# Attention and quantised product on one core: ScalarE casts the first bf16 part of turned queries and keys, and turning and splitting alternate

## The diff under test

Per piece GpSimd no longer adds the rotated halves a second time into the first bf16 part: ScalarE casts it from `rotated`, which now has a buffer for each column half. GpSimd copies the remainder into the second part, in place of a subtraction. Six operations are left, three of turning and three of splitting, and the phases of different pieces alternate (ROPE_SEQ). The stores wait for the split of their piece, and the swaps for the turn that read the same buffer. The tables say in which step the operations and casts stand. In the opening the casts of the first half stand behind the value copies, and the last two of the second half behind the copies of the maxima.

```diff
--- before.py
+++ after.py
@@ -127,11 +127,23 @@
     (2, 0): [("quant", 1)], (2, 5): [("sums", 0)], (2, 10): [("scale", 0)], (2, 11): [("quant", 2)],
     (3, 3): [("quant", 3)],
 }
-ROPE_OPS = 7
-ROPE_HALF = 4 * ROPE_OPS
-ROPE_AT = {(0, 1): [0, 1, 2, 1, 3, 3, 2, 3, 3, 2, 2, 2], (0, 2): [2, 2] + [0] * (NC - 2),
-           (1, 3): [3, 2, 2, 1, 3, 3, 3, 2, 3, 2, 3, 1]}
+
+PIECES = 4
+PHASE = 3
+ROPE_SEQ = [("turn", 0), ("turn", 1), ("split", 0), ("turn", 2), ("split", 1), ("turn", 3), ("split", 2), ("split", 3)]
+ROPE_HALF = PHASE * len(ROPE_SEQ)
+ROPE_AT = {(0, 1): [0, 1, 2, 2, 2, 3, 2, 3, 2, 3, 2, 2],
+           (1, 3): [2] * NC}
+CAST_AT = {(1, 3): (0, 0), (1, 5): (0, 1), (1, 7): (0, 2), (1, 10): (0, 3),
+           (3, 2): (1, 0), (3, 3): (1, 1), (3, 6): (1, 2), (3, 9): (1, 3)}
 assert all(sum(sum(v) for k, v in ROPE_AT.items() if k[0] == h) == ROPE_HALF for h in range(2))
+
+
+def rope_done(phase, piece):
+
+    return PHASE * (ROPE_SEQ.index((phase, piece)) + 1)
+
+
 BY_SCALAR = ("xt", "qk", "v", "mx")
 OF_NEXT, OF_LAST = ("xt", "qk", "v"), ("wo", "tq", "ff")
 PROLOGUE = ([("xt", n) for n in range(4)] + [("qk", n) for n in range(4)] + [("v", n) for n in range(4)]
@@ -222,7 +234,7 @@
         rstd = sb("rstd", [P, SB], F32)
         raw = [sb(f"raw_{z}", [P, S], F32) for z in "qk"]
         swapped = [sb(f"swapped{c}", [P, BANK], F32) for c in range(CHUNKS)]
-        rotated = sb("rotated", [P, BANK], F32)
+        rotated = [sb(f"rotated{c}", [P, BANK], F32) for c in range(CHUNKS)]
         parts = [sb(f"parts{c}", [P, 3, BANK], BF16) for c in range(CHUNKS)]
         v_all = sb("v_all", [P, SB, D], F32)
 
@@ -275,6 +287,7 @@
         side_free = sem("side_free")
         pairs_swapped = [sem(f"pairs_swapped{c}") for c in range(CHUNKS)]
         rope_step = sem("rope_step")
+        first_part = sem("first_part")
         parts_stored = [sem(f"parts_stored{c}") for c in range(CHUNKS)]
         stack_loaded = [sem(f"stack_loaded{g}") for g in range(GROUPS)]
         v_unit_ready = sem("v_unit_ready")
@@ -322,7 +335,7 @@
 
                 sp.wait_ge(side_free, emptied)
                 sp.sem_inc(passed, 1)
-                before = ROPE_HALF * (2 * n + h) + ROPE_OPS * (2 * z + c - 1)
+                before = ROPE_HALF * (2 * n + h) + (rope_done("turn", c) if z else rope_done("turn", 2 + c) - ROPE_HALF)
                 if not (isinstance(n, int) and n == 0 and h == 0 and z == 0):
                     sp.wait_ge(rope_step, before)
                     sp.sem_inc(passed, 1)
@@ -332,7 +345,7 @@
 
             def store_parts(n, h, z, c):
 
-                sp.wait_ge(rope_step, ROPE_HALF * (2 * n + h) + ROPE_OPS * (2 * z + c + 1))
+                sp.wait_ge(rope_step, ROPE_HALF * (2 * n + h) + rope_done("split", 2 * z + c))
                 dst = scratch[z][n, :, P * h:P * (h + 1), BANK * c:BANK * (c + 1)].rearrange("p r s -> r p s")
                 sp.dma_start(dst, parts[c][:, :, :]).then_inc(parts_stored[c], 16)
 
@@ -688,7 +701,7 @@
                 elif kind == "qk":
                     h, z, c = n // 4, n // 2 % 2, n % 2
 
-                    before = ROPE_HALF * (2 * element + h - 1) + 2 * ROPE_OPS * (z + 1)
+                    before = ROPE_HALF * (2 * element + h - 1) + rope_done("split", 2 * z + c)
                     if not (isinstance(element, int) and element == 0 and h == 0):
                         if positive(before):
                             act.wait_ge(rope_step, before)
@@ -711,6 +724,14 @@
                             act.dma_start(stack[0][g][STACK + a:STACK + a + 1, :, :],
                                           max_rows[GH * a:GH * (a + 1), :]).then_inc(max_rows_placed, 16)
 
+            def first_parts(n, h, p):
+
+                c, uses = p % 2, 2 * (2 * n + h) + p // 2
+                act.wait_ge(rope_step, ROPE_HALF * (2 * n + h) + rope_done("turn", p))
+                if positive(16 * uses):
+                    act.wait_ge(parts_stored[c], 16 * uses)
+                nc.scalar.activation(parts[c][:, 0, :], rotated[c][:, :], ACT.Copy).then_inc(first_part, 1)
+
             place_group = [0]
 
             def run(body):
@@ -732,11 +753,20 @@
                                 if kind in BY_SCALAR:
                                     place_group[0] = (gs + 1) % GROUPS
                                     empty(kind, n, body.use(gs, kind, n), b + 1, GROUPS * b + gs + 1)
+                        if (g, ci) in CAST_AT and body.ahead:
+                            first_parts(b + 1, *CAST_AT[g, ci])
 
             for use, (kind, n) in enumerate(PROLOGUE):
+                if (kind, n) == ("qk", 4):
+                    for p in range(PIECES):
+                        first_parts(0, 0, p)
                 empty(kind, n, use, 0, 0)
+            for p in range(2):
+                first_parts(0, 1, p)
             for n in range(2):
                 empty("mx", n, len(PROLOGUE) + n, 0, 0)
+            for p in range(2, PIECES):
+                first_parts(0, 1, p)
             run(FIRST)
             with act.Fori(1, B - 1) as b:
                 run(middle(b))
@@ -975,35 +1005,37 @@
 
             def rope(n, h, k):
 
-                piece, op = k // ROPE_OPS, k % ROPE_OPS
+                (phase, piece), op = ROPE_SEQ[k // PHASE], k % PHASE
                 z, c = piece // 2, piece % 2
-                t = ROPE_HALF * (2 * n + h) + ROPE_OPS * piece
+                half = ROPE_HALF * (2 * n + h)
+                t = half + PHASE * (k // PHASE)
                 cols = slice(BANK * c, BANK * (c + 1))
                 r, w = raw[z][:, cols], swapped[c][:, :]
                 uses = 2 * (2 * n + h) + z
-                if op == 0:
-                    pool.wait_ge(pairs_swapped[c], 32 * (uses + 1))
-                    if k == 0:
-                        pool.wait_ge(tables_loaded, 32)
-                    args = (r, r, cos_t[:, cols], ALU.mult)
+                if phase == "turn":
+                    if op == 0:
+                        pool.wait_ge(pairs_swapped[c], 32 * (uses + 1))
+                        if k == 0:
+                            pool.wait_ge(tables_loaded, 32)
+                        args = (r, r, cos_t[:, cols], ALU.mult)
+                    elif op == 1:
+                        args = (w, w, sin_t[:, cols], ALU.mult)
+                    else:
+                        pool.wait_ge(rope_step, t + 2)
+                        args = (rotated[c][:, :], r, w, ALU.add)
+                    nc.gpsimd.tensor_tensor(*args).then_inc(rope_step, 1)
                 elif op == 1:
-                    args = (w, w, sin_t[:, cols], ALU.mult)
-                elif op == 2:
-                    pool.wait_ge(rope_step, t + 2)
-                    args = (rotated[:, :], r, w, ALU.add)
-                elif op == 3:
-                    if positive(16 * uses):
-                        pool.wait_ge(parts_stored[c], 16 * uses)
-                    args = (parts[c][:, 0, :], r, w, ALU.add)
-                elif op == 4:
-                    pool.wait_ge(rope_step, t + 4)
-                    args = (r, rotated[:, :], parts[c][:, 0, :], ALU.subtract)
-                elif op == 5:
-                    args = (parts[c][:, 1, :], rotated[:, :], parts[c][:, 0, :], ALU.subtract)
+                    pool.wait_ge(rope_step, t + 1)
+                    pool.sem_inc(passed, 1)
+                    nc.gpsimd.tensor_copy(parts[c][:, 1, :], r).then_inc(rope_step, 1)
                 else:
-                    pool.wait_ge(rope_step, t + 6)
-                    args = (parts[c][:, 2, :], r, parts[c][:, 1, :], ALU.subtract)
-                nc.gpsimd.tensor_tensor(*args).then_inc(rope_step, 1)
+                    if op == 0:
+                        pool.wait_ge(first_part, PIECES * (2 * n + h) + piece + 1)
+                        args = (r, rotated[c][:, :], parts[c][:, 0, :], ALU.subtract)
+                    else:
+                        pool.wait_ge(rope_step, t + 2)
+                        args = (parts[c][:, 2, :], r, parts[c][:, 1, :], ALU.subtract)
+                    nc.gpsimd.tensor_tensor(*args).then_inc(rope_step, 1)
 
             def lay_out_values(b, g, emptied):
                 u = GROUPS * b + g
```

## The computation

```python
q, k, v = (split_heads(layernorm(x) @ W.T) for W in (Wq, Wk, Wv))   # x: (8, 1024, 256)
q, k = rope(q, pos), rope(k, pos)       # r1 = x1 cos - x2 sin, r2 = x1 sin + x2 cos
score = where(causal, q @ k.T, -inf)
x = x + (softmax(score / sqrt(16)) @ v, heads joined) @ Wo.T
y = layernorm(x)                        # rows and rhs (256 x 256) quantised to int8 by their largest value
x = x + (q8(y) @ q8(rhs)) * row_scale * column_scale
```

## The kernel as it stood

| | before |
|---|---|
| measured times, us | 1713.0, 1719.86, 1734.17; median 1719.86 |
| span of the profiled execution, us | 1724.2 |
| TensorE / VectorE busy | 1309.2 us (76%) / 1181.7 us (69%) |
| ScalarE / GpSimd busy | 792.8 us (46%) / 765.5 us (44%) |
| mean granted TensorE clock | 0.903 |
| chain that ended last, by engine | PE 45%, DVE 20%, issue 12%, DMA 8%, ACT 5%, POOL 5% |
| two operations of VectorE's L838 at 429.63 us | 0.73 us in all |
| the same two at 447.40 us, GpSimd at work on a piece | 1.68 us in all |

### One profiled run, no edit

One profiled execution on the slowest core, in us unless ns is written; L12 is line 12 of the kernel. 1 busy time (PEld: TensorE's weight loads), 2 busy tenths in 40 slices (PEclk: granted clock), 3 DMA queues, 4 the chain that ended last, 5 costly groups with the idle time before them and its releaser, 6 DMA issues.

```text
span 1724.2 us, 30732 instructions
## 1 busy us (share of the span) xinstructions
PE 1309.2 (76%) x8149; PEld 575.9 (33%) x8288; DVE 1181.7 (69%) x2175; ACT 792.8 (46%) x1793; POOL 765.5 (44%) x788
## 2 busy tenths in 40 slices
PE   5378988868778688777877877787877868789853
PEld 2123333333333233333333333333333333334222
DVE  6486657586875867767667777667777586867625
ACT  1026656435454354544445444554545445455630
POOL 4573745271823727146361555417363271821200
PEclk9689999998999898898999999899999998899975
DMA  3553444426243262513527054261724426151120
GB/s 131 102 103 51 100 86 104 87 60 117 72 81 75 77 100 84 111 48 82 87 87 120 30 112 90 68 116 36 128 56 97 87 60 117 59 112 20 42 61 25
DMA packets 105762, 141.42 MB, mean 82 GB/s; under 512 B 15344, under 2 KB 67824, under 8 KB 105584
## 3 DMA queue, kind: packets, MB, share of 16 engines
q1 hardware_dynamic: 105072, 138.73, 38.6%
q10 hardware_dynamic: 512, 0.53, 0.1%
HBM read 78.38 MB, written 34.60 MB: 66 GB/s over the span
## 4 chain that ended last, share of the span: by engine, by line
PE 45%; DVE 20%; issue 12%; DMA 8%; ACT 5%; POOL 5%; ACTq 2%; SPq 1%; another core or an unknown queue 1%; DVEq 1%; POOLq 0%
PE o_bank L524 11%; PE scores L507 11%; PE max_bank L542 8%; DVE maxima L757 6%; DMA stack_q<-max_rows 6%; PE side_bank L561 6%; ACT probs L670 4%; PE side_bank L576 3%; DVE xn L838 2%; PE max_bank L539 2%; DVE xn L851 2%; ACTq L711 2%; PE side_bank L566 2%; POOL parts L1006 1%; DVE row_amax L842 1%
## 5 line engine op out<-in xcount | busy, mean ns | idle before, releaser
L757 DVE TENSOR_REDUCE maxima<-max_bank 128x1 f32<-128x512 f32 (+4 forms) x1248 | 738.1, 642 | 399.1 <-PE max_bank L542 319.0
L670 ACT ACTIVATE probs<-scores 128x512 f32<-128x512 f32 (+3 forms) x1536 | 657.6, 497 | 552.9 <-PE scores L507 462.5
L507 PE MATMUL scores<-stack_q,stack_k 128*128 128x512 bf16 x1471 | 496.3, 348 | 122.8 <-DMA stack_q<-max_rows 60.2
L542 PE MATMUL max_bank<-stack_k,stack_q 128*128 128x512 bf16 (+3 forms) x1462 | 445.2, 341 | 69.3 <-DVE maxima L757 67.2
L1025 POOL TENSOR_SCALAR_AFFINE_SELECT probs<-probs 128x512 f32<-128x512 f32 x256 | 166.1, 649 | 689.6 <-ACT probs L670 689.5
L524 PE MATMUL o_bank<-probs,v_unit 128*32 128x512 f32 (+3 forms) x3072 | 352.6, 530 | 4.5 <-POOL probs L1025 2.3
L507 PEld LDWEIGHTS scores<-stack_q,stack_k 128*128 128x128 bf16 x1536 | 153.0, 101 | 464.8 <-ACT probs L670 211.9
L539 PE MATMUL max_bank<-mask,ident_b 128*128 128x128 bf16 (+2 forms) x736 | 186.0, 253 | 123.0 <-DVE maxima L757 101.4
L542 PEld LDWEIGHTS max_bank<-stack_k,stack_q 128*128 128x128 bf16 x1536 | 153.9, 102 | 180.2 <-DVE maxima L757 91.3
L539 PEld LDWEIGHTS max_bank<-mask,ident_b 128*128 128x128 bf16 x736 | 73.9, 100 | 198.5 <-DVE maxima L757 138.1
L524 PEld LDWEIGHTS o_bank<-probs,v_unit 128*32 128x32 f32 x3072 | 64.2, 110 | 110.5 <-issue 82.4
(11 more groups left out here) (73 smaller groups left out, 1152.1 us busy)
## 6 DMA issues: line engine op xcount, KB each, us to landing
stack_q<-q_scratch SPq DMA_DIRECT2D x192, 128.0 KB
stack_k<-k_scratch SPq DMA_DIRECT2D x192, 128.0 KB
q_scratch<-parts SPq DMA_DIRECT2D x32, 384.0 KB, 2.6
k_scratch<-parts SPq DMA_DIRECT2D x32, 384.0 KB, 2.6
xt<-x SPq DMA_DIRECT2D x8, 1024.0 KB, 5.7
swapped<-raw_q SPq DMA_DIRECT2D x64, 128.0 KB, 3.4
swapped<-raw_k SPq DMA_DIRECT2D x64, 128.0 KB, 2.2
attn<-o_raw SPq DMA_DIRECT2D x128, 64.0 KB
```

The lines of the kernel that those rows point to most:

```text
L507: nc.tensor.matmul(scores[step % RING][:, 0:w], stack[1][g][:, i, P * kb:P * (kb + 1)], stack[0][g][:, i, q0:q0 + w], start=True, stop=Tru ...
L542: last = nc.tensor.matmul(bank[:, i, :], stack[0][g][:, h0 + i, P * qb:P * (qb + 1)], stack[1][g][:, h0 + i, k0:k0 + kw], start=not diagon ...
L670: nc.scalar.activation(probs[ci % PROB_TILES][:, i, 0:w], scores[step % RING][:, 0:w], ACT.Exp, scale=float(DK) ** -0.5).then_inc(exp_done, 1)
L757: nc.vector.tensor_reduce(maxima[:, part, qb, h0:h0 + heads], bank, AX.X, ALU.max)\
```

## On the chip

The kernel now needs 3.7% more time.

| | before | after |
|---|---|---|
| median, us | 1719.46 | 1784.95 (1773.93 to 1789.15) |
| ratio, 95% interval | | 1.0366 [1.0307, 1.0425] |
| span of the profiled execution, us | 1724.2 | 1772.2 |
| busy TensorE / VectorE / ScalarE / GpSimd, us | 1309 / 1182 / 793 / 766 | 1338 / 1127 / 828 / 650 |
| mean granted TensorE clock | 0.903 | 0.895 |

The kernel became 3.7% slower, 65 us, though GpSimd had 116 us less to do. The medians are of four executions each; the profiled one of the kernel after is the fastest of its four, so the two profiles are only 48 us apart. From the page of the kernel after: busy times, then the chain that ended last by engine, then two groups (busy us, mean ns, idle before and its releaser).

What follows compares the result with a forecast made beforehand. It took the steady state as a chain alternating between TensorE, VectorE and ScalarE, with only the opening bound by GpSimd outright. Sum: 1719.9 + 8 + 17 + 4 - 31 = 1718 us, range 1696 to 1744.

Steps and rivals of the forecast that it cites:

- the term for the casts: Steady state, seven elements: casts between exponentials delay scores; half of 0.6 us on the path, times 56, +17 us.
- the strongest way to a slower time: ScalarE and GpSimd, each waiting in order for the other, delay exponentials and masks 5 us a half; about 1775 us; slower 0.08.
- The bubble behind the swap of keys: Key swap waits behind the store of the first split; each key piece costs GpSimd about 3.3 us.
- late masks: Steady state: the bubbles push a mask late now and then, +4 us.
- the gain forecast from masks that wait less: Steady state: GpSimd is done one slot earlier; 1.5 us an element, part of the -31 us.
- a mask behind turning work: Steady state: GpSimd, busy 44%, enters the chain mainly when a diagonal mask queues behind turning work.
- The opening: First casts stand behind the last value copy, GpSimd idles 9 us; splits end near 70.6 instead of 62.8, about +8 us.
- The gain for VectorE: Steady state: GpSimd leaves VectorE's quantisation alone more often; 3 us an element, part of the -31 us.

## Afterwards

### Why the prediction was wrong

The main cause: the change makes ScalarE wait, in the middle of its exponentials, for GpSimd's turn of a piece, and GpSimd's turn stood in its program behind a small power operation that waits for VectorE's row variances, which come from a TensorE product. A wait far from the critical path thus reached the exponentials and, through the score banks, TensorE. ScalarE stood idle 166 us ahead of its 64 casts, 36 us of it in the opening, and TensorE's waits for the exponentials ahead of its score products rose from 44 to 139 us. With the casts made by GpSimd and all else kept, the kernel took 1697.44 us instead of 1784.95, so the waits that come with casts on ScalarE (GpSimd's for the cast in the opening among them) cost some 87 us and hid a gain of 22. With the turns moved ahead of the power operation, and nothing else, it took 1724.74, so this one order is worth 60 of the 87 us. In the kernel before the change the same move did nothing (1722.14 us, beside 1723.0 without it).

- The forecast was 1718 us in a range of 1696 to 1744, and the time was 1784.95. The step that failed is the term for the casts: it priced a cast by half of its own 0.6 us on ScalarE, 17 us in all. That is the wrong quantity. With 64 casts of the same size on ScalarE that waited for nothing of GpSimd's, and GpSimd making the real ones, the kernel took 1700.52 us, 3 more than without them. The casts' length is all but free on ScalarE, which is busy 47% of the span; their waits were not in the sum.
- The prediction did name the waits, as the strongest way to a slower time, with 1775 us, and gave slower a chance of 0.08. It thought of two engines waiting for each other, and not of what stood ahead of the turn on GpSimd. The diff shows that ScalarE waits for a turn, the kernel's code shows the power operation ahead of it in the same step, and the trace of before has GpSimd waiting 159.5 us for VectorE's variances in 31 waits. Those three put together give the cause; the size came from the runs.
- The bubble behind the swap of keys was seen: 3.3 us was forecast, and GpSimd waited 115 us in 31 such waits, 3.7 us on average. It was priced by late masks, 4 us in all. TensorE waited for a mask 7.1 us in all before and 5.4 after, so that term was next to nothing, and so was the gain forecast from masks that wait less. Nor was a mask behind turning work the main way in which GpSimd entered the chain before: after the opening, masks make up about 5 of GpSimd's some 47 us in it. The bubble does reach a cast (one ScalarE wait of 6.80 us follows a swap wait of 4.04), but taking it away gained nothing in the loop. With the key swaps issued ahead of the stores alone the kernel took 1786.72 us. With both moves it took 1718.01, and the elements of the loop took as long as with the move on GpSimd alone. The bubble also had a use: VectorE quantised undisturbed while GpSimd waited in it, and with the swaps early the mean of one of VectorE's row operations rose from 492 to 856 ns.
- The opening was forecast 8 us longer, as GpSimd finds the first casts behind the value copies and then waits for the swap. This held: the splits of the first half ended at 71.3 us (70.6 forecast, 62.8 before), and the first transfer of maxima came 6.3 us later (119.6 us, 113.3 before).
- The gain for VectorE was right in kind. Its three row operations of the quantisation fell from 721, 946 and 947 ns to 584, 520 and 486, and its busy time by 55 us, though it had the same 2175 instructions. In the last of an element's four groups, where no power operation stands ahead of the turns, an element gained 4.8 us even in the slower kernel. The forecast had 31 us of gain. With the casts on GpSimd, thus without ScalarE's waits and with the opening as long as before (113.6 us), the kernel was 22 us faster than before.

Open is the first of an element's four groups: it has no cast, and yet took 3.7 us more per element in the profile of the changed kernel (44.9 us, 41.1 before), at a granted TensorE clock of 0.82 in three of the six elements of the loop, where before none was under 0.85 and four were at 0.96 or more. It was also longer than before with the turns ahead of the power operation (44.0 us) and with GpSimd making the casts (42.6), so ScalarE's waits are not all of it. No run took it apart.

What the waits do is what the Trainium skill says on "PSUM — Partial Sum Buffer", in "Engine vs sequencer instructions": the queues of ScalarE, VectorE and GpSimd are strict first-in, first-out. The trace agrees, twice in a row: the rest of the turn stood behind the power operation, which waited 6.29 us, and the exponentials stood behind the cast, which waited 7.25 us.

### What to carry to other kernels

Work that is moved to an engine with time to spare costs by what it waits for, not by its length: before it is placed, follow the wait back through the producer's program, and see what stands ahead of the producing operation there and what that waits for in turn. An operation that waits for a slow neighbour can stand harmlessly on an idle engine until another engine begins to depend on that engine; then the operations that others wait for belong ahead of it. A wait that is taken away can come back at the next operation of the same engine (here 225 us at the power operation in place of 180), and it can have kept a neighbour undisturbed.

### What the runs showed of the hardware

VectorE's operations run slower beside GpSimd's. Two operations on 128x256 values took 0.73 us in all alone and 1.68 beside an addition of GpSimd's, which then took 1.73 us itself, against 1.27 for the same addition 11 us earlier. Two others took 0.62 us while GpSimd waited and 2.39 beside a turn and the start of a split. With 116 us less work on GpSimd, and spread otherwise, VectorE's mean for the quantising operation of 128x512 fell from 947 to 486 ns, at the same instructions. Placement can do it too: with as much work on GpSimd (648 and 644 us) and the transfers for the keys' turns issued earlier, the mean of one VectorE group rose from 492 to 856 ns. The Trainium skill, "GPSIMD Engine Reference", "Specifications", has GpSimd's SBUF interfaces shared with VectorE, with contention for VectorE's instructions in a 2-port perf mode or with two SBUF inputs. The means agree with that, but no run here separates it from other contention. VectorE's reductions out of PSUM, on the other hand, kept their mean: 642 ns before and 643 after.

GpSimd's conversion of 128x512 values from f32 to bf16 took 0.61 us in most places, against 1.16 us for a subtraction of the same size, which has two inputs. ScalarE's took 0.63 us.
